# Cross-attention and FFN on one core: the stage between them divided, and the key/value projection in three fp32r products

## The edit

Keys and values: for batches 2 to 31 ScalarE copies each third of the context to fp32r (`cut_ctx`, the high part), GpSimd subtracts to get the low part, and TensorE makes six products (two halves of the contraction, three pairs of parts) in place of two fp32 ones. The weights are cut once (`wk`). ORDER is rearranged for it.

The stage: the blocks 0 and 1 (batches 0 to 15 are done by then) are taken through output projection, residual, LayerNorm and router inside the last batch (LAST); END, after it, has the first two gate/up steps, the choice of experts for these blocks and the output projection of blocks 2 and 3. The rest of blocks 2 and 3 is put between steps 6 and 28 of the first FFN pass. Attention's output is packed by DMA (`pack`) and Wo unpadded, so an output projection has two products to a half instead of four. The weights of the FFN and the residual are loaded earlier, in five pieces, already in the order of the tiles, and SBUF is laid out anew for that; the loads of shares go out per pass.

```diff
-    last vt.2 o.0 u.0 u.1 st.0 st.1 u.2 kv.0.0 o.1 o.2 st.2 u.3 u.4 x3 st.3 pv.0 u.5 st.4 u.6 kv.0.1 u.7 q3 u.8
-    pv.1 u.9 vt.0 u.10 st.5 u.11 st.6 u.12 kv.1.0 u.13 st.7 u.14 pv.2 u.15 u.16 kv.1.1 st.8 qb u.17 u.18 pv.3
-    u.19 vt.1 st.9 u.20 u.21 kv.2.0 u.22 st.10 u.23 st.11 pv.4 kv.2.1 mx qm
+    last cx.0 o.0 st.0 u.0 u.1 o.1 vt.2 st.1 u.2 st.2 kv.0.0 u.3 o.2 st.3 u.4 x3 kv.0.1 u.5 pv.0 u.6 u.7 q3 wk
+    pv.1 u.8 st.4 u.9 st.5 u.10 vt.0 u.11 cx.1 pv.2 qb u.12 st.6 u.13 st.7 u.14 kv.1.0 u.15 kv.1.1 u.16 u.17
+    cx.2 pv.3 u.18 vt.1 u.19 st.8 u.20 st.9 u.21 kv.2.0 u.22 st.10 u.23 kv.2.1 st.11 pv.4 mx qm
     """.split()]
 NPROB, NPV = 4, NC // 2
+LAST = [(w.split(".")[0], *map(int, w.split(".")[1:])) for w in """
+    last o.0 o.1 o.2 st.0 st.1 w.0 w.1 y.0 st.2 st.3 pv.0 x1.0 st.4 st.5 n.0 pv.1 y.1 q.0 st.6 st.7 pv.2 a.0 x1.1 st.8
+    st.9 pv.3 n.1 x2.0 st.10 st.11 q.1 r.0 pv.4 a.1
+    """.split()]
+END = [(w.split(".")[0], *map(int, w.split(".")[1:])) for w in
+       "last o.0 o.1 o.2 g.0 x2.1 r.1 c.0 c.1 g.1 s.0 s.1 y.2 y.3".split()]
+FIRST = 2
...
+X1_23, N23, Q23, A23, X2_23, R23, C23, P23, SHARES23 = 6, 8, 10, 12, 16, 20, 22, 24, 28
...
+        cuts = [[sb(f"cut{p}{a}", [128, 2, 512], F32R, att) for a in range(2)] for p in range(2)]
...
+            if end and not nxt:
+                return LAST if now else END
...
+            def pack(t):
+                sync.wait_ge(norm_step, 4 * 8 * (t + 1))
+                c = slice(t * BLK, t * BLK + BLK)
+                for g in range(G):
+                    sync.dma_start(attn[32 * g + DH:32 * g + 2 * DH, 0:2, c], attn[32 * g:32 * g + DH, 2:4, c]) \
+                        .then_inc(packed[t], 16)
...
-                mm = pe.matmul(misc[:, 0:ks], wkv[:, h, :], kvin[p][:, h, k0:k0 + ks], start=(h == 0), stop=(h == 1))
+                    if isinstance(b, int) and b == 2 and t == 0:
+                        pe.wait_ge(wk_cut[1], 1)
+                    if not isinstance(b, int) or b >= 2:
+                        pe.wait_ge(cx_cut[1], 3 * b + t - 5)
+                if isinstance(b, int) and b < 2:
+                    mm = pe.matmul(misc[:, 0:ks], wkv[:, h, :], kvin[p][:, h, k0:k0 + ks], start=(h == 0), stop=(h == 1))
+                else:
+                    for m, (a, z) in enumerate(PARTS):
+                        mm = pe.matmul(misc[:, 0:ks], wkvp[a][:, h, :], cuts[(p + t) % 2][z][:, h, 0:ks],
+                                       start=(h == 0 and m == 0), stop=(h == 1 and m == 2))
...
+                pe.wait_ge(packed[t], 16 * G)
...
-                    for j in range(J):
-                        mm = pe.matmul(stp[0][:, h, 0:BLK], wo[:, j, h * 128:h * 128 + 128],
-                                       attn[:, j, t * BLK:t * BLK + BLK], start=(j == 0), stop=(j == J - 1))
+                    for j in range(J // 2):
+                        mm = pe.matmul(two_banks(t, 2 * t)[h][:, 0:BLK], wo[:, j, h * 128:h * 128 + 128],
+                                       attn[:, j, t * BLK:t * BLK + BLK], start=(j == 0), stop=(j == J // 2 - 1))
...
-            project_out(0)
...
-                turn_shares(t)
...
+            def between(s, step):
+                for p in range(2):
+                    pe.wait_ge(hid_step, 3 * (s - 2 + p) + 1)
+                    step(2 + p)
...
+            for s in range(FIRST, 2 * NH * NPASS):
                 n, k = divmod(s // 2, NH)
-                t = 2 * n + s % 2
-                if s >= 2:
-                    pe.wait_ge(hid_step, 3 * (s - 2) + 1)
-                pe.wait_ge(gu_cut[1], s // 2 + 1)
-                for o in range(1 if TILES[k] == NH - 1 else 2):
-                    for h in range(2):
-                        for m, (a, z) in enumerate(PARTS):
-                            mm = pe.matmul(stp[s % 2][:, o, 0:BLK], wgup[k % 2][a][:, 2 * o + h, :],
-                                           x2p[z][:, h, t * BLK:t * BLK + BLK],
-                                           start=(h == 0 and m == 0), stop=(h == 1 and m == 2))
-                mm.then_inc(gu_ready, 1)
+                if s == X1_23:
+                    between(s, turn_x1)
+                elif s == X2_23:
+                    between(s, turn_x2)
+                elif s == R23:
+                    between(s, route)
+                elif s == SHARES23:
+                    between(s, turn_shares)
+                gate_up(s)
+                if s == 2:
+                    pe.wait_ge(norm_step, 4 * B)
+                    pe.wait_ge(x2T_done, 4)
+                if s == 3:
+                    pe.wait_ge(ct_done, 2)
                 if k == 1 and n:
-                    pe.wait_ge(out_done, t - 1)
-                if s >= 2:
-                    down(s - 2)
+                    pe.wait_ge(out_done, 2 * n + s % 2 - 1)
+                down(s - 2)
...
+            def cut_ctx(b, i, p, t):
+                n = (p + t + 1) % 2
+                k0, ks = THIRD[(t + 1) % 3]
+                if t == 2:
+                    act.wait_ge(kvin_in[(p + 1) % 2], 16 * (i + 2 + p))
+                if isinstance(b, int) and b < 1:
+                    for q in (1, 2) if b < 0 else (3,):
+                        act.wait_ge(qw_done[q], 48)
+                    if b == 0:
+                        act.wait_ge(q_cut, 6 * NBLK)
+                act.wait_ge(kv_ready, 3 * b + t + 6)
+                src = kvin[(p + 1) % 2 if t == 2 else p]
+                nc.scalar.copy(cuts[n][0][:, :, 0:ks], src[:, :, k0:k0 + ks]).then_inc(cx_cut[0], 1)
...
+            def cut_ctx(b, p, t):
+                n = (p + t + 1) % 2
+                k0, ks = THIRD[(t + 1) % 3]
+                pool.wait_ge(cx_cut[0], 3 * b + t + 2)
+                src = kvin[(p + 1) % 2 if t == 2 else p]
+                nc.gpsimd.tensor_tensor(cuts[n][1][:, :, 0:ks], src[:, :, k0:k0 + ks], cuts[n][0][:, :, 0:ks],
+                                        ALU.subtract).then_inc(cx_cut[1], 1)
```

More of the change, by code:

```diff
@@ L107, in build @@
         identb = sb("identb", [128, 128], BF16)
-        wq = sb("wq", [128, 2, D], F32)
-        wkv = sb("wkv", [128, 2, 128], F32)
-        wo = sb("wo", [128, J, D], F32)
+        early = ExitStack()
+        wq = sb("wq", [128, 2, D], F32, early)
+        wkv = sb("wkv", [128, 2, 128], F32, early)
+        early.close()
+        weights = ExitStack()
+        wkvp = [sb(f"wkvp{a}", [128, 2, 128], F32R, weights) for a in range(2)]
+        weights.close()
+        wdp = [[sb(f"wdp{p}{a}", [128, 2, 128], F32R) for a in range(2) if (p, a) != (1, 1)] for p in range(2)]
+        wo = sb("wo", [128, J // 2, D], F32)
         gate = sb("gate", [128, 2, E], F32)
@@ L153, in build @@
         maskb = probs[1][:, :].bitcast(BF16)[0:B, 0:NK]
[L155 to L160, removed]
+        queries_scope = ExitStack()
+        qparts = [sb(f"qparts{p}", [128, 3, 2, BLK], BF16, queries_scope) for p in (1, 2, 0)]
+        qparts = [qparts[2], qparts[0], qparts[1]]
+        qf = [sb(f"qf{p}", [128, BLK], F32, queries_scope) for p in range(2)]
+        qres = sb("qres", [128, BLK], F32, queries_scope)
+        queries_scope.close()
+        cuts = [[sb(f"cut{p}{a}", [128, 2, 512], F32R, att) for a in range(2)] for p in range(2)]
+        sumT = sb("sumT", [128, 224], F32, att)[:, :]
+        srec = sb("srec", [128, 224], F32, att)[:, :]
+        recT = sb("recT", [128, 7], F32, att)[:, :]
         attn_flat = attn[:, :, :].rearrange("p j t -> p (j t)")
@@ L166, in build, with gap @@
         att.close()
+        def gap(name, size):
+            sb(name, [128, size], U8)
+        resid = sb("resid", [128, 2, T], F32)
         wmoe = sb("wmoe", [128, NH, 6, 128], F32)
[L172 to L180, removed]
+        wdp[1].append(sb("wdp11", [128, 2, 128], F32R))
+        gap("gap0", 2208)
+        owned = [sb("owned0", [128, 3, 2 * BLK], F32)]
+        gap("gap1", 1248)
+        wgup = [[sb(f"wgup{p}{a}", [128, 4, 128], F32R) for a in range(2)] for p in range(2)]
+        owned.append(sb("owned1", [128, 3, 2 * BLK], F32))
+        gap("gap2", 1536)
         silu = [sb(f"silu{p}", [128, BLK], F32) for p in range(2)]
         scaled = [sb(f"scaled{p}", [128, BLK], F32) for p in range(2)]
-        assert NM * D * 4 + 4 * BLK * 4 <= (NCB * 6 + 4) * BLK * 4
+        hid = [sb(f"hid{p}", [128, BLK], F32) for p in range(2)]
+        hidp = [[sb(f"hidp{p}{a}", [128, BLK], F32R) for a in range(2)] for p in range(2)]
+        shareT = sb("shareT", [E, 2 * BLK], F32)
+        gap("gap3", 320)
+        x1nat = sb("x1nat", [TM, 8, D], F32)
+        x2T = [sb(f"x2T{p}", [128, 2, BLK], F32) for p in range(2)]
+        gap("gap4", 768)
+        share = sb("share", [TM, NM, E], F32)
+        chosen = sb("chosen", [TM, NM, E], F32)
         score = sb("score", [TM, NM, E + 2], F32)
@@ L260, in build @@
         norm_step = sem("norm_step")
+        packed = [sem(f"packed{t}") for t in range(NBLK)]
         y_ready = sem("y_ready")
@@ L278, in build @@
         scale_done = sem("scale_done")
-        NWP = 4
```

(226 more changed lines are left out.)

198 lines of the change are left out of this document (78 added, 120 removed).

## The computation

```python
x = x + xattn(layernorm(x), ctx)      # x 32 x 56 x 256, ctx 32 x 1500 x 256, fp32
x = x + ffn(layernorm(x))

# xattn: 16 query heads, 4 key/value heads of 16; ALiBi; softmax over 1500 keys
Q = (query @ Wq) / 4; K = key @ Wk; V = value @ Wv
scores = einsum('bqghd,bkgd->bghqk', Q, K) + m * rel
w = softmax(where(mask, scores, min)); out = einsum('bghqk,bkgd->bqghd', w, V) @ Wo

# ffn: 32 experts of 96, best 6 of a token, and a shared expert of 192
scores = sigmoid(x @ gate_w)
topk_w, topk_i = top_k(scores, 6); topk_w = topk_w / (sum(topk_w) + 1e-20)
routed = einsum('tef,efd,te->td', silu(x @ wg) * (x @ wu), wd, combine)
shared = silu(x @ sg) * (x @ su) @ sd
return routed + shared
```

## Baseline

| | us |
|---|---|
| median of 3 runs | 1261.58 |
| lowest and highest | 1257.43, 1261.98 |
| the profiled execution's own time | 1260.13 |
| its span | 1258.2 |
| TensorE matmul busy | 1189.4 (95%) |
| VectorE (DVE) busy | 849.8 (68%) |
| ScalarE (ACT) busy | 605.7 (48%) |
| GpSimd (POOL) busy | 603.5 (48%) |
| TensorE's share of the chain that ended last | 89% |

### Its profile

One profiled execution on the slowest core, in us unless ns is written; L12 is line 12 of the kernel. 1 busy time (PEld: TensorE's weight loads), 2 busy tenths in 40 slices (PEclk: granted clock), 3 DMA queues, 4 the chain that ended last, 5 costly groups with the idle time before them and its releaser, 6 DMA issues.

```text
span 1258.2 us, 25717 instructions
## 1 busy us (share of the span) xinstructions
PE 1189.4 (95%) x8516; PEld 826.1 (66%) x8516; DVE 849.8 (68%) x1673; ACT 605.7 (48%) x981; POOL 603.5 (48%) x542
## 2 busy tenths in 40 slices
PE   5782999999999999999999999897999999999998
PEld 3341555655555565655556555456899999899997
DVE  7761778878878788877887887457545445544454
ACT  4251666666666666666666666524222222222221
POOL 3261454554544545545455455004555655555554
PEclk9796999999999999999999999996999999999999
DMA  7887554554545455455455454903222314122310
GB/s 208 231 215 179 144 149 130 168 135 130 164 129 167 127 134 162 134 144 156 123 171 133 128 167 129 369 28 70 63 52 58 74 45 102 44 60 50 84 44 30
DMA packets 96509, 158.21 MB, mean 126 GB/s; under 512 B 11482, under 2 KB 80458, under 8 KB 95930
## 3 DMA queue, kind: packets, MB, share of 16 engines
q1 hardware_dynamic: 96370, 157.54, 45.8%
q10 hardware_dynamic: 96, 0.10, 0.0%
HBM read 131.50 MB, written 26.10 MB: 125 GB/s over the span
## 4 chain that ended last, share of the span: by engine, by line
PE 89%; DVE 4%; DMA 3%; SPq 1%; ACT 1%; POOL 1%; issue 1%; POOLq 0%; DVEq 0%; ACTq 0%
PE stp L746 20%; PE sbk L544 14%; PE misc L558 13%; PE obk L523 13%; PE stp L508 11%; PE sbk L732 5%; PE misc L567 4%; PE obk L732 2%; PE misc L732 2%; PE stp L652 2%; DMA k_parts<-kparts 1%; PE sbk L576 1%; PE stp L616 1%; DVE maxp L1159 1%; DMA q_parts<-qparts 1%
## 5 line engine op out<-in xcount | busy, mean ns | idle before, releaser
L1159 DVE TENSOR_REDUCE maxp<-sbk 112x1 f32<-112x512 f32 (+1 forms) x768 | 485.5, 675 | 127.9 <-PE sbk L544 124.8
L796 ACT ACTIVATE probs<-stp 128x896 f32<-128x896 f32 (+1 forms) x384 | 337.7, 915 | 104.2 <-PE stp L508 100.7
L948 POOL TENSOR_TENSOR kres<-kvf,kparts 64x512 f32<-64x512 f32 (+1 forms) x96 | 108.3, 1128 | 384.7 <-ACT kvf L787 384.7
L544 PE MATMUL sbk<-kst,qs 109*112 109x512 bf16 (+1 forms) x768 | 265.6, 386 | 14.8 <-DVE maxp L1159 6.4
L746 PE MATMUL stp<-x2parts,wgup 128*128 128x448 f32 x1224 | 270.0, 369 | 0.7 <-issue 0.7
L746 PEld LDWEIGHTS stp<-x2parts,wgup 128*128 128x128 f32 x1224 | 230.6, 189 | 23.8 <-issue 2.3
L558 PE MATMUL misc<-kvin,wkv 128*128 128x512 f32 (+1 forms) x384 | 200.1, 604 | 10.1 <-DMA wkv<-w_kv 8.7
L508 PE MATMUL stp<-qb,kst 109*128 109x224 bf16 (+1 forms) x1536 | 205.3, 260 | 2.5 <-ACT probs L796 2.5
L508 PEld LDWEIGHTS stp<-qb,kst 109*128 109x128 bf16 (+1 forms) x1536 | 150.9, 101 | 84.5 <-issue 35.2
L916 ACT ACTIVATE silu<-stp 128x448 f32<-128x448 f32 (+1 forms) x104 | 56.7, 546 | 280.2 <-PE stp L746 280.2
L523 PE MATMUL obk<-probs,vaug 128*32 128x224 f32 (+1 forms) x3072 | 190.1, 359 | 0.0
(11 more groups left out here) (110 smaller groups left out, 999.7 us busy)
## 6 DMA issues: line engine op xcount, KB each, us to landing
kvin<-ctx_tr SPq DMA_DIRECT2D x32, 1500.0 KB, 6.3
kst<-k_parts SPq DMA_DIRECT2D x64, 192.0 KB
owned<-shares SPq DMA_DIRECT2D x32, 336.0 KB, 5.5
k_parts<-kparts SPq DMA_DIRECT2D x64, 128.0 KB, 3.1
kst<-k_parts SPq DMA_DIRECT2D x64, 128.0 KB
owned<-shares SPq DMA_DIRECT2D x32, 224.0 KB, 4.8
kst<-k_parts SPq DMA_DIRECT2D x32, 178.5 KB
qst<-q_parts SPq DMA_DIRECT2D x8, 672.0 KB, 9.8
```

Source lines behind the costliest of these rows:

```text
L544: pe.matmul(sbk[u % 2][0:TQ, 0:ks], qs[n][:, q * TQ:q * TQ + TQ], kst[n][:, q // 2, k0:k0 + ks], start=True, stop=True).then_inc(s_ready, 1)
L796: nc.scalar.activation(probs[c % NPROB][0:ks, :].rearrange("k (a n) -> k a n", a=2), stp[c % 2][0:ks, :, 0:448], ACT.Exp).then_inc(exp_don ...
L948: nc.gpsimd.tensor_tensor(kres[:, 0:ts], kvf[n][0:64, 0:ts], kparts[n][:, 0, 0:ts], ALU.subtract).then_inc(k_cut, 1)
L1159: nc.vector.tensor_reduce(maxp[:, q, t:t + 1], sbk[w[1] % 2][0:TQ, 0:THIRD[t][1]], AX_X, ALU.max).then_inc(max_done, 1)
```

## Measured

Faster: a run takes 1.8% less time than it did.

The changed kernel takes 1236.57 us (median of 4 runs, 1235.98 to 1239.20), the kernel before 1261.48 us in the same session: a ratio of 0.982, 95% interval 0.980 to 0.983, so 24.9 us faster. The forecast was 1212 us, 49.6 us faster; the time lies in its range, the gain is half of what was counted.

The account below looks back on a forecast made before the run. TensorE was taken to bound the attention part; 35 us from the projection (45 less 10) and 17 less 2 us from the stage, together 50 us off 1261.6, gave 1212 us, range 1192 to 1240 us.

Parts of the forecast that it names:

- The new projection: Attention, 30 of 32 batches: 18 fp32r products replace fp32 projections; 45 us saved, 10 us lost to waits, 35 kept.
- The stage off the path: Between attention and FFN, 816.4 to 870.7 us: dividing the stage gains 17 us, less 2 us for new waits.
- products that stay: Stage between attention and FFN: some 33 us of remaining products still cost TensorE time, inside last batch and FFN.
- The price of the products: Projection per batch: fp32 6.25 us of TensorE, 18 fp32r products 4.4 us; 55 us in all, counted as 45.
- Four engines with room: Attention: added cuts and copies fit; four engines near 90%, in program order, make TensorE wait, 10 us lost.
- rival of cuts that come too late: Attention: POOL's late cuts and ACT copies delay TensorE 180 us, some 1370 us; slower by over 0.5%: chance 0.06.

## Afterwards

### Why the prediction was half right

The main cause of the measured outcome: the 24.9 us come almost all from the divided stage, which alone took the kernel from 1260.85 to 1239.39 us. The new projection, forecast to bring 35 us (45 saved, 10 lost to waits), brought about 3 to 4. Both of its terms failed, about equally: the products save 30 us and not 45, and waits take 23 us of them and not 10. The start of the attention took 3 us more. These waits run through SyncE's queue of DMA, which the forecast did not count at all. The changed kernel's period is set by a loop through the context load which that queue issues, 45.0 us for two batches, and just below it, at 22.15 us per batch, stands the queue's own turn.

That the time still lay in the forecast range was luck: the stage brought some 4 us more than its 15, and with 15 us the time would have been about 1241 us, just outside.

**The stage off the path: right, and a little small.** Forecast 17 us less 2 for new waits; from the last copy of the maxima to the end the kernel gained 19.3 us, and with the stage divided and nothing else changed 21.5 us. The forecast's own terms, a stage of 54.3 us less some 33 us of products that stay, make 21 us, not 17. TensorE's first gate/up product begins 52.2 us earlier, and the FFN behind it is 28.9 us longer (387.5 to 416.4 us), since products of the last two blocks now stand in it. The last batch, with the first two blocks in it, is longer too: 21.8 us from the last copy of the maxima to the first gate/up product, where the old attention ended after 15.7 us.

**The price of the products: mis-sized.** The forecast took 6.25 us of fp32 projection against 4.4 us for 18 fp32r products, 1.8 us per batch, cut to 1.5 for overlapping records. With nothing else in the way (context parts cut once, mask rows placed once) TensorE stayed busy all the time at a period of 21.71 us against 22.75: the products save 1.04 us per batch, 30 us in 29 batches. The error is in the fp32 term. In this kernel and in the kernel before, the chain of waits is TensorE's alone between 235 and 685 us. The fp32 projection has 23.2% of it before, 5.3 us per batch, and the fp32r products have 18.9% here, 4.1 us. The share of busy time overstated the fp32 product: it gives 1.04 us for one product of two records, while the chain has most products of 512 columns at 0.86 to 1.00 us.

**Four engines with room: the step that failed.** The forecast looked at TensorE, ACT, POOL and DVE and lost 10 us to their waits on each other. Their busy times came out as counted (POOL 413.6 of 500 us, 18.6 us per batch, where 19.3 were forecast), and leaving out the cuts on ACT and POOL, and with them the wait on the load, gained only 10 us. What was missed is the queue between them. For every third of the keys SyncE issues two writes to DRAM, waits until they have landed, and issues four DMAs that place them; a context load comes between. With the cuts left out, that queue waited for its own key writes for 172.4 of 450 us and on engines for 1.5 us, and the period was 22.15 us, against 22.75 us before the change. So even without the cuts the gain was capped at about 0.6 us per batch, not 1.5. The old kernel's trace hides how near this limit was: its queue waited on engines for 53.0 of 450 us, 2.7 us per batch. But 1.7 us of these lay behind the context load and were no room: from the load's issue to the next placing it took 7.0 us on average, whether the first key write was issued 2.3 us behind the load, as in the old kernel, or 0.56 us, as with the cuts left out.

**The test of the queue.** Three issues fewer per batch, with the same work on every engine, took the changed kernel from 1236.57 to 1224.65 us (period 22.50 to 22.11) and the kernel without the cuts from 1226.69 to 1210.75 us (22.15 to 21.71); in the kernel with the fp32 projection the period stayed at 22.75 us. Without the cuts this is the queue's own turn, which was full. In the changed kernel it need not be: there the issues also stand in the loop below, one placing per round. From the last key placing to the load it was 1.46 us, with the mask row not placed 0.58 us; by estimate that is 0.44 us per batch, about the 0.39 us gained. Of the 1.04 us that TensorE gives, the change realised 0.25.

**The loop through the context load: what holds the changed kernel.** Before, TensorE read the context itself. Now ACT must copy it first, and in ACT's order the copy of values out of `misc` stands behind that copy, and TensorE's next projection needs `misc` empty: 11.5 of TensorE's 11.8 idle us between 235 and 735 us are waits for it. So the load stands in a loop of two batches: context load, ACT's copy, the copy of values, projection and the products behind it, key cuts, key write, placing, context load. The chain of waits comes back to the load every 44.7 to 45.2 us, twice the period of 22.50 us. The load issued one third of the keys earlier gave 4.5 us (period 22.27); issued one third later it gave a period of 30.7 us and 1480.49 us. The forecast's rival of cuts that come too late named the right kind of wait, but put it on POOL's place in the order, at 180 us, and not on the load and ACT's order. Early load and shorter queue together gave 1218.70 us, period 21.93; the last 0.22 us to 21.71 went with the cuts themselves, by which of their waits was not separated. An order with the copy of values ahead of ACT's copy of the next context was not run.

The Trainium skill, DMA: Bandwidth & Descriptors, section "Queues, rings and completion order", says that a semaphore increment lands only after every earlier write from that DMA engine, across its queues. The trace agrees, though it cannot tell this rule from plain waiting behind the load's data: the two key writes of a third, at most 192 KB together, took 2.4 us by themselves, and 5.8 to 6.0 us when the first was sent 0.5 us behind the 1.5 MB context load, whose own median is 6.4 us.

**The start: not forecast.** The third copy of the maxima came 2.9 us later, at 145.8 us. With the stage divided and the old projection kept it came at 142.9 us, as in the old kernel, and with the cuts left out at 145.8 us, so it belongs to the new projection and its order, but not to the later cuts; why stays open.

### What to carry to other kernels

Before taking work off the busiest engine, write down the next limit for every in-order queue, the one that issues DMA included: its issues, and its waits on its own transfers, per period. A queue that waits almost only for its own writes is full, although no row of busy time says so. Its waits on engines may be no room while a transfer of its own is still in flight. Test it by taking away a few issues and nothing else, and look in the chain whether what you shortened was the queue's turn or a loop through it.

When a buffer that TensorE read directly gets a copy in front of it, its load must land earlier by the length of that copy, and where the load stands in the issuing queue, and what stands behind the copy in its engine's order, must be looked at again.

Price a product by its part of a chain that is TensorE's alone rather than by its share of busy time, in which records of neighbours overlap.

### What the runs showed of the hardware

A SyncE issue of a key placing held the queue for 0.60 us (median; 0.57 to 0.62 us in every run between 235 and 685 us). With the cuts left out, the 19 issues per batch and the steps between them took 276 of 450 us of the queue, its waits the rest.

When the late load left TensorE waiting about 7 us in every batch, the granted clock of the stretch from 235 to 685 us was 0.89 instead of 1.00. It was 0.50, the lower of its two levels (1.2 GHz), from 459.2 to 465.8 us, where TensorE came out of such a wait, and 1.00 from 466.0 to 489.5 us. Three products just behind the wait took 1.56 us where they took 0.71 us later in the batch: part of the 30.7 us is that slower clock, and not the loop alone.
